# Two changes in a two-layer decoder kernel: cross-attention masks by 32-row products, and re-ordered fronts of the relative attention

**Profile.** How to read it: one execution, slowest core, us unless ns; L and a number is a source line. 1 busy time by engine, 2 the same in 40 slices (tenths; PEclk the granted TensorE clock), 3 DMA queues, 4 the chain that set the end, 5 groups by cost and what they waited for, 6 DMA issues and landing times.

```text
span 1573.2 us, 43832 instructions
## 1 busy us (share of the span) xinstructions
PE 1347.7 (86%) x17837; PEld 849.6 (54%) x17837; DVE 999.1 (64%) x2511; ACT 743.4 (47%) x1846; POOL 236.6 (15%) x216
## 2 busy tenths in 40 slices
PE   5888888696489999999994889988998899899755
PEld 3343434294256676676663347634763476357645
DVE  4566675523467777777773677677767775778533
ACT  1323142352066666666661438533853384438433
POOL 2011121124030003030002020003000300030035
PEclk8989899898699999999997999989999999999868
DMA  9700000012340010100003200000000000000031
GB/s 315 270 16 1 16 1 8 12 56 74 116 152 4 10 38 4 26 21 10 10 4 78 50 1 2 3 1 14 1 4 1 14 2 1 1 14 2 1 96 51
DMA packets 56615, 59.07 MB, mean 38 GB/s; under 512 B 27853, under 2 KB 42064, under 8 KB 55264
## 3 DMA queue, kind: packets, MB, share of 16 engines
q1 hardware_dynamic: 53600, 50.97, 10.1%
q0 software_dynamic: 2528, 5.27, 1.0%
q10 hardware_dynamic: 288, 0.03, 0.0%
HBM read 32.56 MB, written 24.14 MB: 36 GB/s over the span
## 4 chain that ended last, share of the span: by engine, by line
PE 73%; DVE 13%; ACT 4%; issue 3%; SPq 3%; DMA 3%; POOL 1%; ACTq 0%; POOLq 0%; DVEq 0%
PE ps L1167 8%; PE ps L1582 5%; PE ps L1596 5%; PE ps L1563 5%; PE ps L265 5%; PE ps L1147 5%; PE ps L1157 4%; PE ps L1188 4%; DVE arena L612 4%; PE ps L1553 3%; PE ps L486 3%; PE ps L1202 2%; PE ps L510 2%; PE ps L1605 2%; PE ps L838 1%
## 5 line engine op out<-in xcount | busy, mean ns | idle before, releaser
L1300 DVE TENSOR_REDUCE nmax<-ps 128x1 f32<-128x512 f32 x256 | 166.6, 683 | 61.5 <-PE ps L1157 60.8
L1641 ACT ACTIVATE arena<-ps,arena 128x512 f32<-128x512 f32 (+3 forms) x256 | 133.6, 532 | 83.5 <-DVE arena L1702 81.5
L1260 ACT ACTIVATE arena<-ps,nmax 128x512 f32<-128x512 f32 x172 | 119.0, 692 | 84.4 <-DVE nmax L1300 83.4
L1702 DVE TENSOR_REDUCE arena<-ps 128x1 f32<-128x512 f32 (+3 forms) x256 | 115.7, 484 | 33.1 <-PE ps L1568 32.7
L1308 DVE COPY arena<-ps 128x512 f32<-128x512 f32 x128 | 87.9, 687 | 35.1 <-PE ps L1167 33.5
L612 DVE TENSOR_REDUCE arena<-ps 128x8 f32<-128x1232 f32 x64 | 88.9, 1436 | 30.1 <-PE ps L474 30.1
L1582 PE MATMUL ps<-sqc,arena 128*128 128x128 f32 x640 | 95.8, 284 | 12.7 <-DVE arena L1712 11.1
L265 PE MATMUL ps<-identb 128*128 128x512 bf16 x366 | 103.9, 447 | 1.4 <-DVE kcol L746 1.4
L1167 PE MATMUL ps<-sqc,arena 128*128 128x128 f32 x688 | 94.2, 280 | 1.8 <-ACT arena L1270 0.9
L1712 DVE TENSOR_SCALAR arena<-arena 128x512 f32<-128x512 f32 (+3 forms) x256 | 92.1, 392 | 5.7
L1651 ACT COPY arena<-ps 128x512 f32<-128x512 f32 x160 | 85.9, 597 | 12.5 <-PE ps L1582 12.5
(11 more groups left out here) (352 smaller groups left out, 2588.5 us busy)
## 6 DMA issues: line engine op xcount, KB each, us to landing
xs_d<-onehot SPq DMA_DIRECT2D x4, 2560.0 KB, 27.8
cw<-in_cw SPq DMA_DIRECT2D x2, 2048.0 KB, 12.0
rv<-in_rv SPq DMA_DIRECT2D x2, 1536.0 KB, 17.6
late<-in_gw SPq DMA_DIRECT2D x3, 1024.0 KB, 10.6
arena<-gs_d SPq DMA_DIRECT2D x23, 129.0 KB, 2.1
onehot<-q_s SPq DMA_DIRECT2D x96, 8.0 KB
arena<-xs_d SPq DMA_DIRECT2D x23, 64.0 KB, 1.8
xs_d<-arena SPq DMA_DIRECT2D x23, 64.0 KB, 1.6
```

What stands on the lines that cost most here:

```text
L1260: nc.scalar.activation(PB[k % 6], ps[:, k % 5, :], ACT.Exp, bias=nmax[:, u:u + 1], accum_out=rsum[:, b % 2, u:u + 1]).then_inc(SD["exp"], 1)
L1300: nc.vector.tensor_reduce(nmax[:, k % NU:k % NU + 1], ps[:, k % 5, :], AX.X, ALU.max, negate=True)\
L1641: ins = nc.scalar.activation(TF["p%d" % (n % 2)][:, h * S + c0:h * S + c1], ps[:, FSB[n % 2][h], c0:c1], ACT.Exp, bias=TF["nmax"][:, k8:k8 ...
L1702: ins = nc.vector.tensor_reduce(TF["nmax"][:, k8:k8 + 1], ps[:, FSB[n % 2][h], c0:c1], AX.X, ALU.max, negate=True)
```

**Starting point.**

- median of 3 runs: 1577.72 us (1574.89 to 1577.82)
- the profiled execution: 1574.96 us
- its span: 1573.2 us
- TensorE matmul busy: 1347.7 us, 86%
- VectorE busy: 999.1 us, 64%
- ScalarE busy: 743.4 us, 47%
- mean granted TensorE clock: 0.934
- chain that ended last: PE 73%, DVE 13%, ACT 4%, issue 3%, SPq 3%, DMA 3%

**Task.**

```python
x = x + linear_attention(layernorm(x))                    # stage A
x = x + cross_attention(layernorm(x), ctx, masks)         # stage B, 16 heads, 154 keys
x = x + top1_moe(layernorm(x))                            # stage C, 8 experts
x = x + relative_attention(layernorm(x), rel_k, rel_v)    # stage D, 16 heads of 8
x = x + causal_cross_attention(layernorm(x), ctx)         # stage E, 16 heads, 154 keys
x = x + block_with_rotary_attention_and_top2_moe(x)       # stages F and G

# stage B
scores = einsum('bqhd,bkhd->bhqk', q, k) * SCALE
scores = where(attn_mask, -inf, scores); scores = where(key_padding_mask, -inf, scores)
out = einsum('bhqk,bkhd->bqhd', softmax(scores), v) @ Wo.T + bo
# stage D
scores = (einsum('bhqd,bhkd->bhqk', q, k) + einsum('qmd,qkd->qmk', q, rel_k[dist])) / sqrt(8)
out = (einsum(attn, v) + einsum(attn, rel_v[dist])) @ Wo.T + bo
# stage E masks keys k > q
```

**Modification.** In the second pass, the mask product `hide(j)` used a 128x128 identity as weight and a mask that repeats each of 32 rows four times. It now takes 32 rows of both, another 32 for each head group, in TensorE's four row groups (`tile_position`); the weight `repeat` holds four 32x32 identities side by side in each row group, and VectorE makes it once, ahead of the first mask. In stage E the mask has 160 columns, in stage B 512.

In the D fronts: four instead of fourteen filler products ahead of the transposes of batches 1 to 3; the stores of k, v and x are issued by ScalarE (v and x of a batch while the next batch is in its front), no longer by SyncE; SyncE waits for the store of q alone before it issues the eight loads of q; the loads for batch 0's own products are issued in batch 1's front rather than in batch 0's; and VectorE's `build_own` and `build_first` stand after the last front.

```diff
-            for _ in range(0 if k == "G" and b + 1 < B else FILL[k][0]):
+            for _ in range(0 if k == "G" and b + 1 < B else 4 if k == "D" and b else FILL[k][0]):
...
             def hide(j):
                 for g in range(NG4):
                     o = ps[:, (NG4 * j + g) % NXP, :]
+                    rows = slice(GR * g, GR * (g + 1))
                     if k == "B":
-                        ins = nc.tensor.matmul(o, identb[:, :], amaskT[:, j, :], start=False, stop=True, skip_group_check=True)
+                        ins = nc.tensor.matmul(o, repeat[rows, :], amaskT[rows, j, :], start=False, stop=True,
+                                               skip_group_check=True, tile_position=(GR * g, 0))
                     else:
-                        ins = nc.tensor.matmul(o[:, 0:KP], identb[:, :], xmaskT[:, j, :], start=False, stop=True,
-                                               skip_group_check=True)
+                        ins = nc.tensor.matmul(o[:, 0:KP], repeat[rows, :], xmaskT[rows, j, :], start=False, stop=True,
+                                               skip_group_check=True, tile_position=(GR * g, 0))
...
+            ch(nc.vector.tensor_reduce(tmp[:, 0:GR], c["ident"].rearrange("p (g k) -> p k g", k=GR), AX.X, ALU.add))
+            nc.vector.tensor_copy(repeat[:, :].rearrange("p (h k) -> p h k", h=HG), tmp[:, 0:GR].unsqueeze(1).to_broadcast([P, HG, GR]))\
+                .then_inc(s_flipped, 1)
...
             if b + 1 < B:
                 act_root(act, b + 1, "D")
+            if b:
+                act_D0_spill(act, b - 1)
             kb = COLB.index("D_bk")
             act.wait_ge(SD["kp"], b * 3 + 2)
             if b:
-                act.wait_ge(SD["spill"], b * 48)
+                act.wait_ge(SD["kst"], b * 16)
             nc.scalar.activation(TD0["kt"], ps[:, 2 + 3 * (b % 2), :], ACT.Identity, bias=colb[:, kb:kb + 1]).then_inc(SD["kt"], 1)
+            act.wait_ge(SD["kt"], b + 1)
+            nc.scalar.dma_start(one_s(k_s, b), TD0["kt"]).then_inc(SD["kst"], 16)
+
+        def act_D0_spill(act, b):
+
+            act.wait_ge(SD["v"], b + 1)
+            nc.scalar.dma_start(one_s(v_s, b), TD0["v"]).then_inc(SD["spill"], 16)
+            nc.scalar.dma_start(one_s(x_s, b), own_x(b).rearrange("p i n -> p (i n)")).then_inc(SD["spill"], 16)
...
             dve.wait_ge(SD["kp"], b * 3 + 3)
             if b:
-                dve.wait_ge(SD["spill"], b * 48)
+                dve.wait_ge(SD["spill"], b * 32)
...
+        def sp_D0(sp, b):
+            sp.wait_ge(SD["qt"], b * 2 + 2)
+            sp.dma_start(one_s(q_s, b), q_t[:, :]).then_inc(SD["qsp"], 16)
+            sp.wait_ge(SD["qsp"], 16 * b + 16)
+            sp_D_other(sp, 0, b, (0, 1) if b + 1 < B else (0,))
             if b == 1:
-                build_own(dve, nc.vector, 0)
-            if b == 2:
-                build_first(dve, 0)
-
-        def sp_D0(sp, b):
-            one = lambda a, b: a[b:b + 1].rearrange("o p n -> p (o n)")
-            sp.wait_ge(SD["qt"], b * 2 + 2)
-            sp.dma_start(one(q_s, b), q_t[:, :]).then_inc(SD["qsp"], 16)
+                sp.dma_start(QO, one_s(q_s, 0)).then_inc(SD["ldk"], 16)
+                sp.wait_ge(SD["kst"], 16)
+                sp.dma_start(KT[0], one_s(k_s, 0)).then_inc(SD["ldk"], 16)
             if b + 1 == B:
-                sp.wait_ge(SD["qsp"], 16 * B)
-                sp_D_other(sp, 0, b, (0,))
-            sp.dma_start(one(x_s, b), own_x(b).rearrange("p i n -> p (i n)")).then_inc(SD["spill"], 16)
-            sp.wait_ge(SD["kt"], b + 1)
-            sp.dma_start(one(k_s, b), TD0["kt"]).then_inc(SD["spill"], 16)
-            sp.wait_ge(SD["v"], b + 1)
-            if b + 1 == B:
-                sp.dma_start(VT[0], one(v_s, 0)).then_inc(SD["ldv"], 16)
-            sp.dma_start(one(v_s, b), TD0["v"]).then_inc(SD["spill"], 16)
-            sp.wait_ge(SD["spill"], b * 48 + 48)
-            if b + 1 < B:
-                sp.wait_ge(SD["qsp"], 16 * b + 16)
-                sp_D_other(sp, 0, b, (0, 1))
-            if b == 0:
-                sp.dma_start(QO, one(q_s, 0)).then_inc(SD["ldk"], 16)
-                sp.dma_start(KT[0], one(k_s, 0)).then_inc(SD["ldk"], 16)
+                sp.wait_ge(SD["spill"], 32 * B)
+                sp.dma_start(VT[0], one_s(v_s, 0)).then_inc(SD["ldv"], 16)
 
         def act_D0_other(act):
             act.wait_ge(SD["qsp"], 16 * B)
             sp_D_other(nc.scalar, 0, B - 1, (1,))
+            act_D0_spill(act, B - 1)
...
             dve.wait_ge(s_prep, 7)
             nc.vector.tensor_reduce(rvcol[:, 0:1], rvd, AX.X, ALU.add).then_inc(s_prep, 1)
+            build_own(dve, nc.vector, 0)
+            build_first(dve, 0)
             dve_D(dve)
```

More of the change, by code:

```diff
@@ L112, in decoder @@
         cmask = sb("cmask", [P, 2, P], BF16)
+        repeat = sb("repeat", [P, P], BF16)
         dec_row = sb("dec_row", [P, S])
@@ L579, in act_X @@
             if k == "B":
-                act.wait_ge(s_flipped, NPER + 5)
+                act.wait_ge(s_flipped, NPER + 6)
             for n in range(NPER * NG4):
@@ L602, in dve_X @@
             if k == "B" and b == 0:
-                dve_prepare(dve)
+                dve_prepare(dve, ch)
                 dve_masks(dve)
@@ L757, in pool_prepare, with dve_prepare @@
             nc.gpsimd.tensor_copy(cmask[:, :, :], causal_in[:, 2:4, :]).then_inc(s_mask, 1)
-        def dve_prepare(dve):
+        def dve_prepare(dve, ch):
             dve.wait_ge(s_const[1], 16 * len(GROUPS[1]))
@@ L966, in decoder @@
         SDq = [sem("s_d_ldq%d" % i) for i in range(2)]
-        SD = {n: sem("s_d_" + n) for n in ("qsp", "ldk", "ldv", "kp", "kt", "qt", "v", "spill", "ld", "a", "rk", "rv", "sc", "max", "exp", "t", "pta",
+        SD = {n: sem("s_d_" + n) for n in ("qsp", "kst", "ldk", "ldv", "kp", "kt", "qt", "v", "spill", "ld", "a", "rk", "rv", "sc", "max", "exp", "t", "pta",
                                            "ptv", "pv", "oex", "sum", "rin", "ee", "r", "yn", "y2", "yst", "ao", "at")}
@@ L1032, in act_D0, with one_s @@
             if b:
-                act.wait_ge(SD["spill"], b * 48)
+                act.wait_ge(SD["kst"], b * 16)
             nc.scalar.activation(TD0["kt"], ps[:, 2 + 3 * (b % 2), :], ACT.Identity, bias=colb[:, kb:kb + 1]).then_inc(SD["kt"], 1)
+            act.wait_ge(SD["kt"], b + 1)
[4 more added lines that the diff above has]
+            nc.scalar.dma_start(one_s(x_s, b), own_x(b).rearrange("p i n -> p (i n)")).then_inc(SD["spill"], 16)
+        def one_s(a, b):
+            return a[b:b + 1].rearrange("o p n -> p (o n)")
         def by_unit(a, z):
@@ L1268, in copy @@
                 if Q == 0:
-                    act.wait_ge(SD["spill"], 48 * B)
+                    act.wait_ge(SD["spill"], 32 * B)
+                    act.wait_ge(SD["kst"], 16 * B)
                 nc.scalar.copy(PT[:, Q % 2, j, :], ps[:, TB[0], :]).then_inc(SD["pta"], 1)
@@ L1356, in dve_D @@
                 top(k)
-            dve.wait_ge(SD["spill"], 48 * B)
+            dve.wait_ge(SD["spill"], 32 * B)
+            dve.wait_ge(SD["kst"], 16 * B)
             for Q in range(NQ):
@@ L2109, in _ @@
             load_ctx(0, 1)
+            sp.wait_ge(SD["kst"], 16 * B)
+            sp.wait_ge(SD["spill"], 32 * B)
             sp_D_load(sp, 1)
@@ L2133, in _ @@
                     pe_masks(pe)
-                    pe.wait_ge(s_flipped, NPER + 5)
+                    pe.wait_ge(s_flipped, NPER + 6)
                 pe_X(pe, b, "B")
```

**Forecast.** TensorE, then ScalarE, was taken to bound the first cross attention's second pass, and SyncE's queue the D fronts; 10 + 1.5 + 6 = 17.5 us off 1577.7 us gave about 1560.5 us, range 1552 to 1570 us.

**After the run.** Change in run time: -1.5%.

| | before | after |
|---|---|---|
| median | 1576.31 us (4 runs, 1572.75 to 1577.82) | 1553.13 us (4 runs, 1545.98 to 1555.81) |
| ratio | 1 | 0.985, 95% interval 0.9818 to 0.9882 |
| profiled execution | 1574.96 us | 1545.98 us |
| its span | 1573.2 us | 1544.2 us |
| TensorE matmul busy | 1347.7 us | 1329.5 us |

What follows compares the result with a forecast made beforehand.

Steps and rivals of the forecast that it cites:

- the three savings of the forecast, 10, 1.5 and 6 us: 10 us in the first cross attention's second passes, 1.5 us in the second cross attention, 6 us in the D fronts.
- the 1.5 us that did not come: Second cross attention (stage E): the saving from its lighter mask products, given as 1 to 2 us and summed as 1.5.
- The mask products, forecast 10 us in stage B: First cross attention's second pass: four mask products fall from 0.97 to 0.22 us per 32-key block; 10 us over four batches.
- ScalarE takes over the pace, a pass 2.5 us shorter instead of 3.75: Stage B's second pass: ScalarE's exponentials, 2.43 us a block, limit the gain as TensorE's period falls from 3.25 to 2.5 us.
- 1 to 2 us in the second cross attention: Stage E: masks have only 160 columns and ScalarE nearly bounds it already, so only 1 to 2 us are saved.
- SyncE's queue sets the D fronts and the change frees it: Relative attention's fronts: SyncE waits for stores before issuing loads; waiting for the query store alone, it needs about 8 us a batch.
- The moved builds were charged to the path, so 6 us instead of 9: D fronts: last query store lands some 9 us earlier, but builds of 3.72 and 2.37 us follow the last value front.
- Fewer fillers charged with nothing: D fronts: fewer filler products may leave the clock low, but off the path; no time was counted for them.
- A lower clock from less work on TensorE, feared as the strongest way to a slower kernel: Whole kernel: lower TensorE clock, masks gaining only 5 us and first scores 10 us later give 1583 us; slower 0.03.

**Why the prediction was right, and where a step of it was wrong.**

The forecast was 1560.5 us, 1552 to 1570 us, and faster with a chance of 0.94; 1553.13 us was measured, 23.2 us less than before instead of about 17.5 (the three savings of the forecast, 10, 1.5 and 6 us, give 1560.2 us). The main cause of the outcome is threefold: the stretch from stage B's first second pass (the one that computes transposed scores) to the end of the experts is 9.9 us shorter, the D fronts 8.6 us, and D's attention, whose code did not change, 7.6 us, in all 26 us in the two profiled executions, of which the later stages give 2 back. That the total came near the forecast is in part luck: a gain of 7.6 us that the forecast did not have outweighs the 1.5 us that did not come.

- **The mask products, forecast 10 us in stage B: right.** Four row-tiled products took 0.22 us where four full-height ones took 0.97 us, as the shift products already showed. With the masks changed alone, the stretch from the first second pass to the end of the experts fell from 304.9 to 295.0 us. That this is just the 10 us of the forecast is luck, as the next step shows. The Trainium skill's page "TensorE: Matmul & The Clock Gate", section "Measured speedup vs the span model", gives 3.07 times for four 32-row products of 512 columns; here the trace has 0.97 to 0.22 us, 4.4 times, and the trace decides.
- **ScalarE takes over the pace, a pass 2.5 us shorter instead of 3.75: right in kind, a little too high.** The passes fell by 2.2, 1.6, 1.2 and 2.2 us, 7.0 us in sum. With no mask product at all in stage B, the three passes at the full granted clock lost only another 0.2, 0.2 and 0.6 us of the 0.9 to 1.1 us that was taken from TensorE. The rest of the 9.9 us lies between the passes; no run here separates it.
- **1 to 2 us in the second cross attention: not to be seen.** At the full granted clock a pass there did fall, from 14.1 to 13.5 us, and at a clock of 0.86 from about 15.2 to 14.4 us, but in every kernel at least one of the four passes is slower, 15.2 to 17.2 us: after, the second took 16.2 us at a mean granted clock of 0.76, against 13.5 us at 1.00 for the first. Stages E to G took 752.7 to 754.8 us in the three kernels with the old masks and 753.7 to 757.1 us in the five with the new ones.
- **SyncE's queue sets the D fronts and the change frees it: right.** The stores of q, which pace the fronts, were issued 8.1 to 8.6 us apart, as the forecast's 8 us a batch had it, where it was 9.2 to 12.3 us; the last landed at 26.9 us after the first was issued, where it was 35.0 us.
- **The moved builds were charged to the path, so 6 us instead of 9: wrong.** The forecast put the 3.7 and 2.4 us of builds (VectorE's multiplications that lay out q for batch 0's scores) behind the last value front, and that front behind a late store. The fronts took 34.2 us instead of 42.8, 8.6 us less. VectorE did wait for ScalarE's stores in the fronts of batches 1 and 2, 1.55 and 0.41 us, but not in the last. The moved builds ran while SyncE's and ScalarE's queues still issued loads; the last build, which stood there before the change too, still waited 3.42 us for a load. The 2.37 us row by which the forecast priced one moved build is of this last build; the moved one takes as long, so the sum is not touched. With the builds put back into VectorE's fronts, and all else as changed, VectorE waited 12.03 us for the load of k and the fronts took 43.3 us: the new fronts are short only with the move. What each part of the new fronts gives without the others was not run.
- **Fewer fillers charged with nothing: wrong, and the largest miss.** The forecast said of the fillers (products ahead of the transposes whose results nothing reads) only that the clock might stay low, off the path. That much held: in the changed kernel the mean granted clock of the fronts is 0.78 with four fillers and 0.87 with fourteen, at 34.2 and 34.6 us. But D's attention took 391.7, 394.6 and 391.3 us in the three kernels with fourteen filler products in the D fronts of batches 1 to 3, and 384.1 to 386.5 us in the five with four, whatever their masks, stores or builds. With four fillers in the kernel before and nothing else changed, the time fell to 0.9922 of before, about 12 us. In D TensorE pauses for 0.1 to 2.1 us at places where it waits for no engine and no data, nine times in each kernel with fourteen fillers and four to six times in those with four; in the kernel before the pauses add up to 5.25 us, in the changed one to 1.85 us.
- **A lower clock from less work on TensorE, feared as the strongest way to a slower kernel: it did not make the kernel slower.** The mean granted clock is 0.931 after and 0.934 before; in the fronts 0.78 and 0.77. It shows in places: all twelve second passes of stage B with the old masks ran at 1.00, and of the twenty with the new ones or none five ran below it, four at 0.89 and one at 0.79. A pass at 0.89 took 15.0 us where it took 14.6 us at 1.00, so this cost 0.4 us here. That the lighter products are the reason is not shown.

By their places and times the pauses in D are waits for TensorE's own instructions. These arrive as packets of 16,384 bytes, 256 instructions each. In eight kernels all 51 pauses end a whole number of such blocks apart, by the count of TensorE's instructions, and 1.15 to 1.69 us after the end of a packet; at none of the 632 block boundaries so found does TensorE go on sooner than 1.15 us after one. The Trainium skill's page "Runtime: NRT & Kernel Launch", section "Instruction fetch mechanics", says that each engine streams its instructions in blocks of 256 and that the cost of crossing a block is mostly hidden. The traces agree with both: 143 packets for some 36,600 instructions, and no pause of 0.1 us or more at 581 of the 632 boundaries. The 30 filler products that were taken out are 60 instructions with their weight loads, so that without them every later boundary falls elsewhere in the program.

Three things stay open. Which boundaries pause is not shown: kernels with the same number of instructions share the possible places, but not every pause. The pauses' own time accounts for 3.4 of the 7.6 us; the rest is not separated (behind one pause of 0.73 us, the next two products also took 1.04 us of the chain), and in two of the kernels with four fillers the pauses add up to 4.8 and 5.7 us although D's attention took no more than 386.5 us. And the timed runs are less clear than the traces: with fourteen fillers put back into the changed kernel the median was 1555.5 us at a ratio of 0.9858, within the interval of the whole change, while four fillers in the kernel before gave 0.8%.

**What to carry to other kernels.**

A product of an identity with a matrix that repeats each of 32 rows four times can be cut to 32 rows in four row groups; look at how the neighbouring row-tiled products stand in the chain to price it, and then ask which engine stops the gain. When several engines feed a front, put work that waits for a load behind the loop, not into it: what counts is not its own time but the wait ahead of it, here 12 us in front of 3.7 us of work. Then see that the loads are issued in the order in which the work now needs them. In a long unrolled kernel compare stages that did not change as well: sixty instructions fewer, far ahead, moved 7 us in the traces here, and would otherwise be booked as the gain of something else. Where an engine stops without a wait, look at the instruction packets and at the place in blocks of 256.

**What the runs showed of the hardware that was not expected.**

- TensorE pauses inside runs of identical products for want of instructions. All 51 such pauses in eight traces of D's attention end at a boundary between blocks of 256 instructions, and 1.15 to 1.69 us after the end of an instruction packet of 16,384 bytes. They sit elsewhere in the program when 30 products are taken out, mostly more than 100 us earlier; the time from one group of 32 score products to the next was 7.23 us twice at one such place with fourteen fillers, and 5.50 us twice with four.
- Such a pause costs more than its own length. Behind one of 0.73 us the chain spent 1.04 us on the two products that were left of 32, where it spent 1.09 us on the 30 ahead of it. The two were no slower in themselves, 0.61 and 0.59 us where those ahead took 0.59 us, but they started 0.45 us apart instead of overlapping.
- Taking fillers out of the old fronts shortened these by 1.7 us (42.84 to 41.12 us) though SyncE's queue sets them; no run separates why.
